# The last expert stage: output scaling moved from ScalarE to VectorE, one part of the weight split moved to GpSimd, routing steps placed elsewhere

## Chip, cores and metric

The kernel runs on one core of a Trainium2 chip. The time is device microseconds of one launch. Before the change the median of three runs was 991.34 us (988.74 to 991.91).

## The reference

Four layers are added to `x` (4 x 512 x 256) in turn: attention, a top-1 mixture of experts, attention with projections, and an expert-choice mixture. The change is in the last:

```python
def _L1_ffn_ref(x, gate_w, w1, w2):       # n = 4, t = 512, d = 256, 8 experts
    k = int(EXPERT_CAP * t / NUM_EXPERTS)  # 128 tokens for each expert and sequence
    probs = jnp.transpose(jax.nn.softmax(jnp.einsum('ntd,de->nte', x, gate_w), axis=-1), (0, 2, 1))
    g, m = jax.lax.top_k(probs, k)
    xin = jax.vmap(lambda xb, mb: xb[mb])(x, m)
    h = jax.nn.gelu(jnp.einsum('nekd,edf->nekf', xin, w1))
    h = jnp.einsum('nekf,efd->nekd', h, w2)
    weighted = g[..., None] * h
    out = jnp.zeros((n * t, d), dtype=jnp.float32).at[flat_idx].add(weighted.reshape(-1, d))
    return out.reshape(n, t, d).astype(jnp.bfloat16)
x = x + _L1_ffn_ref(_layernorm(x, axis=-1), L1_ffn_gate_w, L1_ffn_w1, L1_ffn_w2)
```

## The kernel before

`moe_top_k` goes through 16 turns (N): the 8 experts for sequences 0 and 1, then the 8 again for sequences 2 and 3. In a turn TensorE makes the hidden values (48 matmuls in each half, L1852: the weights' and the tokens' high and low parts give three products), transposes the next turn's tokens, and then makes the outputs of two sequences (24 matmuls for each, L1884). ScalarE applies gelu and casts the next turn's weights to their high parts, 1 MB at a time, and scales the outputs (L1787). VectorE subtracts to get the low parts (L1910, L1915), and GpSimd does some of the second ones (L1759); GpSimd also issues the gathers of tokens and the scatters of scaled outputs. During turns 1 to 5 VectorE picks, in 16 rounds of three instructions, the tokens of sequences 2 and 3, and turn 6 (DONE_IN) finishes that choice with small TensorE steps between the matmuls. The next turn's first matmul waits for the low part of the first half of the weights, its second half for that of the second.

Of the kernel before, what the change touches and what calls it, by code (L numbers as in the profile page):

```python
# [1623 lines left out]
def moe_top_k(nc, m, dram):  # L1624

    with ExitStack() as ctx:
# [61 lines left out]
        ps_x = m.ps_max[:, 0].rearrange("p (c n) -> p c n", c=DC)  # L1688
        ps_sel = m.ps_max[:, 1]
        DONE_IN = E - 2  # L1690
        LOW_ON_POOL = (2, 4, 5)
        ROUNDS_IN = {1: (0, 1, 4), 2: (4, 5, 7), 3: (7, 8, 11), 4: (11, 12, 15), 5: (15, 16, 16)}

        with nc.Block(no_gpsimd_drain=True) as block:

# [77 lines left out]

            @block.scalar
            def _(act):
                def weights_high(i, part):

                    act.wait_ge(w_in[part], 16 * (i + 1))
                    cols = slice(part * HALF, (part + 1) * HALF)
                    nc.scalar.copy(wr[i % 2][0][:, cols], wf[:, cols]).then_inc(w_hi[part], 1)  # L1780

                def weighted(i, b):

                    if b == 0 and i >= 2:
                        act.wait_ge(y_added[i % 2], 16 * GB * (i // 2))
                    act.wait_ge(y_full, GB * i + b + 1)
                    nc.scalar.activation(ys[:, i % 2, b], y_bank[b][:, 0:D], ACT.Identity, scale=m.gate_w[:, GB * (i // E) + b, i % E:i % E + 1]).then_inc(y_copied, 1)  # L1787

                def split_high(i):

                    act.wait_ge(x_full, i + 1)
                    nc.scalar.copy(xt[:, 0], ps_x).then_inc(x_high, 1)

                split_high(0)
                nc.scalar.activation(gelu_first[:], m.ident[:, 0:1], ACT.Gelu_apprx_tanh)
                act.wait_ge(m.root_ready, B)
                for j in range(TB):
                    n = TB * (B - 1) + j
                    ins = nc.scalar.activation(ln.xn[B - 1][:, j], x[:, n], ACT.Identity, bias=m.neg_mean[:, n:n + 1], scale=m.rstd[:, n:n + 1])
                ins.then_inc(m.xl_ready, 1)  # L1800
                for i in range(N):
                    for q in range(PAIRS):
                        act.wait_ge(h_full, PAIRS * i + q + 1)
                        bank = m.ps_st[:, q].rearrange("p (f w) -> p f w", f=2)
                        nc.scalar.activation(hr[:, 0, 2 * q:2 * q + 2], bank, ACT.Gelu_apprx_tanh)  # L1805
                        wait_from(act, h_split, PAIRS * (i - 1) + q + 1)
                        nc.scalar.activation(hf[:, q], bank, ACT.Gelu_apprx_tanh).then_inc(h_copied, 1)  # L1807
                    if i + 1 < N:
                        split_high(i + 1)
                    for b in range(GB):  # L1810
                        if i + 1 < N:
                            weights_high(i + 1, b)
                        weighted(i, b)
                    if i == 0:
                        act.wait_ge(m.max_off, 2)
                        nc.scalar.activation(sel.prob, sel.work, ACT.Exp).then_inc(m.exp_done, 1)

            @block.tensor
            def _(pe):
# [17 lines left out]
                    ins.then_inc(x_full, 1)  # L1837

                turn(0)
                for _ in range(3):  # L1840
                    pe.matmul(m.ps_st[:, 0, 0:P], m.ident[:], m.ident[:], start=True, stop=True)
                terms = ((0, 0), (1, 0), (0, 1))
                for i in range(N):
# [3 lines left out]
                    for fc in range(FC):  # L1847
                        if i and fc % 2 == 0:
                            pe.wait_ge(h_copied, PAIRS * (i - 1) + fc // 2 + 1)
                        for c in range(DC):  # L1850
                            for wp, xp in terms:
                                ins = pe.matmul(m.ps_st[:, fc // 2, fc % 2 * W:(fc % 2 + 1) * W], wr[k][wp][:, c * F + fc * P:c * F + (fc + 1) * P], xt[:, xp, c],  # L1852
                                                start=(c == 0 and (wp, xp) == (0, 0)), stop=(c == DC - 1 and (wp, xp) == (0, 1)))
                        if fc % 2:
                            ins.then_inc(h_full, 1)
                        if i == 0 and fc == 4:
                            turn_tiles(0)
                        if i == 1 and fc == 4:
                            pe.wait_ge(m.picks_ready, 3)
                            for j in range(2):  # L1860
                                ins = pe.transpose(ps_sel[0:ROWS, T // 2 + j * P:T // 2 + (j + 1) * P], sel.prob_j[:, j].rearrange("p h b e -> p (h b e)"), m.ident[:])
                            ins.then_inc(picks_turned, 1)
                        if i == DONE_IN and fc == 1:
                            pe.wait_ge(m.picks_ready, 4)
                            pe.transpose(ps_sel[:, 0:ROWS], sel.best, m.ident[0:ROWS, 0:ROWS])
                            pe.transpose(ps_sel[:, ROWS:2 * ROWS], sel.best_tok, m.ident[0:ROWS, 0:ROWS]).then_inc(picks_turned, 1)
                        if i == DONE_IN and fc == 5:
                            pe.wait_ge(m.picks_ready, 5)
                            for what in range(2):
                                ins = pe.matmul(ps_sel[:, T // 2 + what * GB * E:T // 2 + (what + 1) * GB * E], m.turned[:], sel.picks[:, what, 1], start=True, stop=True)  # L1870
                            ins.then_inc(picks_turned, 1)
                    if i + 1 < N:
                        turn(i + 1)
                    if i == 0:
# [2 lines left out]
                    for b in range(GB):  # L1877
                        if i:
                            pe.wait_ge(y_copied, GB * (i - 1) + b + 1)
                        for fc in range(FC):  # L1880
                            if b == 0:
                                pe.wait_ge(h_split, PAIRS * i + fc // 2 + 1)
                            for hp, wp in terms:
                                ins = pe.matmul(y_bank[b][:, 0:D], hr[:, hp, fc, b * P:(b + 1) * P], wr[k][wp][:, HALF + fc * D:HALF + (fc + 1) * D],  # L1884
                                                start=(fc == 0 and (hp, wp) == (0, 0)), stop=(fc == FC - 1 and (hp, wp) == (0, 1)))
                        ins.then_inc(y_full, 1)
                        if i == 0 and b == 0:
                            pe.wait_ge(m.xt_copied, B + 1)
# [11 lines left out]
            def _(dve):  # L1900
# [11 lines left out]
                def second_low(i):  # L1912

                    dve.wait_ge(w_hi[1], i + 1)
                    dve.tensor_tensor(wr[i % 2][1][:, HALF:], wf[:, HALF:], wr[i % 2][0][:, HALF:].bitcast(F32), ALU.subtract).then_inc(w_lo[1], 1)  # L1915

                def keep_tiles(c):

                    dve.wait_ge(m.xt_full, B + c)
# [2 lines left out]
                def rounds(r0, r1):  # L1922

                    for r in range(r0, r1):
                        pick(dve, chain, sel, r)
                    if r0 < r1 == ROUNDS:
                        dve.tensor_scalar(sel.best_tok, sel.best_at, m.row_base[:, 1:2], None, ALU.add).then_inc(m.picks_ready, 1)

                def total(b):
# [9 lines left out]
                for i in range(N):  # L1939
                    for q in range(PAIRS):  # L1940
# [4 lines left out]
                        if i == 1 and q == 2:  # L1945
                            dve.wait_ge(picks_turned, 1)
                            chain.link(dve.tensor_copy(sel.rows[:, 0], ps_sel[0:ROWS, T // 2:T]))
                        if i == DONE_IN and q == 1:
                            dve.wait_ge(picks_turned, 2)
                            dve.tensor_copy(sel.picks, ps_sel[:, 0:2 * ROWS].rearrange("p (w h n) -> p w h n", w=2, h=2)).then_inc(m.picks_ready, 1)  # L1950
                        if i == DONE_IN and q == 2:
                            dve.wait_ge(picks_turned, 3)
                            other = [ps_sel[:, T // 2 + what * GB * E:T // 2 + (what + 1) * GB * E] for what in range(2)]
                            better_half(dve, chain, m, sel, 1, other).then_inc(routed, 1)
                    if i + 1 < N:
                        split_x(i + 1)
                    if i == 0:
                        keep_tiles(1)
                        first_low(1)
                        dve.wait_ge(m.logits_full, 1)  # L1960
                        chain.link(dve.tensor_copy(m.logits[:, NT - TB:], ps_sel[:, 0:TB * E].rearrange("p (n e) -> p n e", e=E)))
                        lg = m.logits[:, GT:]
                        chain.link(dve.tensor_reduce(sel.top, lg, AX.X, ALU.max))
                        dve.tensor_tensor(sel.work, lg, sel.top.unsqueeze(2).to_broadcast([P, GT, E]), ALU.subtract).then_inc(m.max_off, 1)
                    if i in ROUNDS_IN:
                        rounds(*ROUNDS_IN[i][0:2])
                    if i and i + 1 < N:
                        first_low(i + 1)
                    if i + 1 < N and i + 1 not in LOW_ON_POOL:
                        second_low(i + 1)  # L1970
                    if i == 0:
                        dve.wait_ge(m.exp_done, 2)
                        weights_for_rows(dve, chain, sel).then_inc(m.picks_ready, 1)
# [147 lines left out]
```

## Time and profile before

| what | before |
|---|---|
| median of three runs | 991.34 us |
| profiled execution | 991.91 us, span 990.1 us |
| TensorE matmul busy | 903.0 us (91%) |
| VectorE busy | 635.6 us (64%) |
| ScalarE busy | 562.9 us (57%) |
| GpSimd busy | 342.6 us (35%) |

The span is the stretch from the first to the last instruction of the profiled execution. The busy shares are averages over four layers; the stage with the change takes about the last 210 us of the span. Its first hidden matmul (L1852) starts at 782.00 us and its last output matmuls end at 980.4 us.

### The profile page before, as it was taken

The page shows a single profiled execution, that of the slowest core. Times are in us where ns is not written, and L with a number is a line of the kernel's source. Part 1 is how long each engine was busy: PE and PEld are TensorE (multiplying, and loading weights), DVE is VectorE, ACT ScalarE, POOL GpSimd, SP SyncE. Part 2 cuts the span into 40 slices and gives each one's busy share as a digit, 9 for nine tenths or more (in the row PEclk, how much of TensorE's full clock was granted, in tenths as well). Part 3 has the DMA queues.
Part 4 walks back from the last instruction along what each step waited for, and adds up shares of the span by engine and source line. Part 5 has one row for each costly group of instructions (what it writes and reads, how often), then busy time and mean ns, then how long its engine had stood idle before and what let it go on. Part 6 is the DMA issues. An engine that isn't in the chain of part 4 may idle for free.

```text
span 990.1 us, 17716 instructions
## 1 busy us (share of the span) xinstructions
PE 903.0 (91%) x6852; PEld 619.3 (63%) x6852; DVE 635.6 (64%) x1097; ACT 562.9 (57%) x837; POOL 342.6 (35%) x351
## 2 busy tenths in 40 slices
PE   4289999999898999999879998899989799999997
PEld 4133344444658999999753443334444699999997
DVE  7578989998450111111597784788869679866685
ACT  2138877778242323323324785676757577777883
POOL 7696664000001223222240402300102537867541
PEclk9559999999788999999986998999999999999999
DMA  7879482501449999997673526343002457778875
GB/s 263 180 216 221 107 198 71 97 4 63 167 170 404 366 338 346 331 348 266 160 197 67 133 46 119 120 86 69 4 23 88 139 164 219 221 232 235 276 209 146
DMA packets 57223, 176.03 MB, mean 178 GB/s; under 512 B 8480, under 2 KB 30368, under 8 KB 44416
## 3 DMA queue, kind: packets, MB, share of 16 engines
q1 hardware_dynamic: 40928, 139.26, 46.9%
q0 software_dynamic: 13008, 29.37, 10.9%
q10 hardware_dynamic: 3216, 6.43, 1.8%
q8 instruction: 47, 0.77, 0.3%
q14 instruction: 24, 0.20, 0.1%
HBM read 133.48 MB, written 40.50 MB: 176 GB/s over the span
## 4 chain that ended last, share of the span: by engine, by line
PE 36%; DVE 10%; ACT 3%; issue 2%; POOL 1%; DMA 0%; ACTq 0%; POOLq 0%; DVEq 0%
PE ps_ring L1852 8%; PE ps_out L880 6%; PE ps_ring L861 5%; PE ps_misc L1884 3%; PE ps_out L1884 3%; DVE a_row_max L1138 3%; PE ps_ring L846 3%; PE ps_misc L773 1%; PE ps_misc L736 1%; PE ps_misc L719 1%; PE ps_misc L711 1%; ACT a_probs L1007 1%; ACT e_hr L1805 1%; DVE x_res L1046 1%; ACT e_hf L1807 0%
## 5 line engine op out<-in xcount | busy, mean ns | idle before, releaser
L1138 DVE TENSOR_REDUCE a_row_max<-ps_ring 128x2 f32<-128x1024 f32 x256 | 308.3, 1222 | 73.6 <-PE ps_ring L846 72.2
L1007 ACT ACTIVATE a_probs<-ps_ring 128x1024 f32<-128x1024 f32 x256 | 261.3, 1023 | 104.4 <-PE ps_ring L861 101.9
L880 PE MATMUL ps_out<-a_probs,a_vaug 128*32 128x256 f32 x2048 | 168.2, 402 | 2.0 <-ACT a_out_sb L1013 1.3
L846 PE MATMUL ps_ring<-a_ka,a_qa 52*128 52x512 f32 (+1 forms) x512 | 123.3, 483 | 29.9 <-DMA a_ka<-scratch_k_scr 18.8
L861 PE MATMUL ps_ring<-a_qa,a_ka 56*128 56x512 f32 (+1 forms) x512 | 132.7, 515 | 3.6 <-DVE a_row_max L1138 3.1
L1440 ACT ACTIVATE e_hid<-ps_ring,e_wts 128x128 f32<-128x128 f32 x184 | 52.3, 370 | 116.9 <-PE ps_ring L1528 55.5
L861 PEld LDWEIGHTS ps_ring<-a_qa,a_ka 56*128 56x128 f32 (+1 forms) x512 | 49.4, 189 | 97.0 <-issue 68.4
L846 PEld LDWEIGHTS ps_ring<-a_ka,a_qa 52*128 52x128 f32 (+1 forms) x512 | 52.8, 204 | 63.4 <-ACT a_probs L1007 21.3
L880 PEld LDWEIGHTS ps_out<-a_probs,a_vaug 128*32 128x32 f32 x2048 | 41.0, 109 | 79.8 <-issue 75.5
L1528 PEld LDWEIGHTS ps_ring<-e_xst,e_wts 128*128 128x128 f32 x736 | 88.1, 196 | 2.1 <-issue 1.0
L1528 PE MATMUL ps_ring<-e_xst,e_wts 128*128 128x128 f32 x736 | 88.3, 280 | 0.6 <-DVE e_xst L1609 0.6
L1540 PE MATMUL ps_ring<-e_wts,e_hid 128*128 128x256 f32 x368 | 83.7, 381 | 0.5 <-ACT e_hid L1440 0.5
L1540 PEld LDWEIGHTS ps_ring<-e_wts,e_hid 128*128 128x128 f32 x368 | 68.1, 190 | 9.7 <-ACT e_hid L1440 1.2
L1753 POOL DMA_INDIRECT scratch_acc<-e_ys,token x30 | 61.4, 2046 | 36.0 <-DMA scratch_acc<-e_ys,token 15.2
L1942 DVE TENSOR_TENSOR e_hr<-e_hf,e_hr 128x512 fp32r<-128x512 f32 x64 | 43.8, 695 | 34.4 <-ACT e_hf L1807 29.2
L1387 POOL DMA_INDIRECT scratch_ys<-e_ys,e_to_row x23 | 22.8, 990 | 123.3 <-DVE e_ys L1618 123.3
L1618 DVE TENSOR_TENSOR e_ys<-ps_ring,e_wts 128x256 f32<-128x256 f32 x23 | 9.8, 425 | 75.8 <-PE ps_ring L1540 75.8
L1615 DVE TENSOR_TENSOR e_xst<-ps_misc,rms_t 128x256 f32<-128x256 f32 x22 | 9.3, 425 | 76.3 <-PE ps_misc L1505 76.3
L1805 ACT ACTIVATE e_hr<-ps_ring 128x512 fp32r<-128x512 f32 x64 | 38.4, 600 | 30.8 <-PE ps_ring L1852 30.8
L1852 PE MATMUL ps_ring<-e_xt,a_ka 128*128 128x256 f32 x384 | 49.1, 287 | 1.4 <-DVE e_xt L1905 0.8
L1852 PEld LDWEIGHTS ps_ring<-e_xt,a_ka 128*128 128x128 f32 x384 | 47.4, 194 | 2.0 <-issue 1.0
L1852 PE MATMUL ps_ring<-e_xt,a_qa 128*128 128x256 f32 x384 | 47.3, 282 | 0.2
(316 smaller groups left out, 1373.5 us busy)
## 6 DMA issues: line engine op xcount, KB each, us to landing
a_probs<-in_w SPq DMA_DIRECT2D x32, 1024.0 KB
e_wts<-in_w SPq DMA_DIRECT2D x23, 1156.0 KB
e_wts<-in_w SPq DMA_DIRECT2D x23, 1024.0 KB
a_qa<-scratch_q_scr SPq DMA_DIRECT2D x28, 384.0 KB, 8.9
a_ka<-scratch_k_scr SPq DMA_DIRECT2D x28, 384.0 KB, 7.3
scratch_q_scr<-a_qst POOLq DMA_DIRECT2D x36, 256.0 KB, 3.4
scratch_k_scr<-a_kst POOLq DMA_DIRECT2D x9, 512.0 KB, 11.8
scratch_q_scr<-a_qst SPq DMA_DIRECT2D x12, 256.0 KB, 3.4
```

Source lines behind the costliest of these rows:

```text
L846: ins = pe.matmul(to[:, par], qa[rows, b % 2, g, p, qt * P:(qt + 1) * P], ka[rows, b % 2, g, p], start=True, stop=True)
L861: ins = pe.matmul(to[:, par], ka[rows, b % 2, g, p, kc * P:(kc + 1) * P], qa[rows, b % 2, g, p], start=True, stop=True)
L880: ins = pe.matmul(m.ps_out[VW * h:VW * (h + 1), cols], vaug[:, b % NV, kc, HG * g + h], probs[:, t % 3, h, cols], start=(kc == 0 and half ...
L1007: nc.scalar.activation(probs[:, t % 3, 2 * half:2 * half + 2], unit("s", n), ACT.Exp, scale=HD ** -0.5).then_inc(exp_done, 1)
L1138: dve.tensor_reduce(row_max[:, s % 3, qt, :, p], unit("m", n), AX.X, ALU.max).then_inc(mx_read, 1)
L1440: nc.scalar.activation(hid[:, k, fc], m.ps_st[:, 2 * k + half, q * P:(q + 1) * P], ACT.Silu, bias=wts[:, k, w1_cols + FC * D + fc:w1_cols ...
L1528: ins = pe.matmul(m.ps_st[:, 2 * k + half, q * P:(q + 1) * P], wts[:, k, c * F + fc * P:c * F + (fc + 1) * P], xst[:, k, c], start=(c == 0 ...
L1540: ins = pe.matmul(m.ps_max[:, k, 0:D], hid[:, k, fc], wts[:, k, w1_cols + fc * D:w1_cols + (fc + 1) * D], start=(fc == 0), stop=(fc == FC ...
L1753: pool.indirect_dma_start(dram["acc"], bass.IndirectOffsetOnAxis(m.token[:, e, b0 + b:b0 + b + 1], 0), ys[:, i % 2, b], None, compute_op=A ...
L1805: nc.scalar.activation(hr[:, 0, 2 * q:2 * q + 2], bank, ACT.Gelu_apprx_tanh)
L1852: ins = pe.matmul(m.ps_st[:, fc // 2, fc % 2 * W:(fc % 2 + 1) * W], wr[k][wp][:, c * F + fc * P:c * F + (fc + 1) * P], xt[:, xp, c], start ...
L1884: ins = pe.matmul(y_bank[b][:, 0:D], hr[:, hp, fc, b * P:(b + 1) * P], wr[k][wp][:, HALF + fc * D:HALF + (fc + 1) * D], start=(fc == 0 and ...
```

## The change

ScalarE no longer scales the outputs: VectorE does it, that of sequence 0 after the low part of the first half, that of sequence 1 after the place of the second. ScalarE casts both weight halves one after the other. GpSimd makes the second low part of turns 2 to 6, where it made that of turns 2, 4 and 5. At most one selection round (in turn 1) stands ahead of the first low part. The small steps that finish the choice in turn 6 come later: the transposes after the last group of hidden matmuls, the reordering matmuls within the output matmuls of the first sequence, and the comparison on VectorE after the split of the next tokens. Eight idle matmuls instead of three stand before the first turn.

```diff
-        LOW_ON_POOL = (2, 4, 5)
-        ROUNDS_IN = {1: (0, 1, 4), 2: (4, 5, 7), 3: (7, 8, 11), 4: (11, 12, 15), 5: (15, 16, 16)}
+        LOW_ON_POOL = range(2, 7)
+        ROUNDS_IN = {1: (0, 1, 4), 2: (4, 4, 7), 3: (7, 7, 10), 4: (10, 10, 13), 5: (13, 13, 16)}
...
-                def weights_high(i, part):
-
-                    act.wait_ge(w_in[part], 16 * (i + 1))
-                    cols = slice(part * HALF, (part + 1) * HALF)
-                    nc.scalar.copy(wr[i % 2][0][:, cols], wf[:, cols]).then_inc(w_hi[part], 1)
-
-                def weighted(i, b):
-
-                    if b == 0 and i >= 2:
-                        act.wait_ge(y_added[i % 2], 16 * GB * (i // 2))
-                    act.wait_ge(y_full, GB * i + b + 1)
-                    nc.scalar.activation(ys[:, i % 2, b], y_bank[b][:, 0:D], ACT.Identity, scale=m.gate_w[:, GB * (i // E) + b, i % E:i % E + 1]).then_inc(y_copied, 1)
+                def weights_high(i):
+
+                    for part in range(2):
+                        act.wait_ge(w_in[part], 16 * (i + 1))
+                        cols = slice(part * HALF, (part + 1) * HALF)
+                        nc.scalar.copy(wr[i % 2][0][:, cols], wf[:, cols]).then_inc(w_hi[part], 1)
...
                     if i + 1 < N:
                         split_high(i + 1)
-                    for b in range(GB):
-                        if i + 1 < N:
-                            weights_high(i + 1, b)
-                        weighted(i, b)
+                        weights_high(i + 1)
...
-                for _ in range(3):
+                for _ in range(8):
                     pe.matmul(m.ps_st[:, 0, 0:P], m.ident[:], m.ident[:], start=True, stop=True)
...
-                        if i == DONE_IN and fc == 1:
+                        if i == DONE_IN and fc == 7:
                             pe.wait_ge(m.picks_ready, 4)
...
-                        if i == DONE_IN and fc == 5:
-                            pe.wait_ge(m.picks_ready, 5)
-                            for what in range(2):
-                                ins = pe.matmul(ps_sel[...], m.turned[:], sel.picks[:, what, 1], start=True, stop=True)
-                            ins.then_inc(picks_turned, 1)
...
+                            if i == DONE_IN and b == 0 and fc == 3:
+                                pe.wait_ge(m.picks_ready, 5)
+                                for what in range(2):
+                                    ins = pe.matmul(ps_sel[...], m.turned[:], sel.picks[:, what, 1], start=True, stop=True)
+                                ins.then_inc(picks_turned, 1)
...
+                def weighted(i, b):
+                    if b == 0 and i >= 2:
+                        dve.wait_ge(y_added[i % 2], 16 * GB * (i // 2))
+                    dve.wait_ge(y_full, GB * i + b + 1)
+                    dve.tensor_scalar(ys[:, i % 2, b], y_bank[b][:, 0:D], m.gate_w[:, GB * (i // E) + b, i % E:i % E + 1], None, ALU.mult).then_inc(y_copied, 1)
...
-                        if i == DONE_IN and q == 1:
+                        if i == DONE_IN and q == 2:
                             dve.wait_ge(picks_turned, 2)
...
-                        if i == DONE_IN and q == 2:
-                            dve.wait_ge(picks_turned, 3)
-                            other = [...]
-                            better_half(dve, chain, m, sel, 1, other).then_inc(routed, 1)
                     if i + 1 < N:
                         split_x(i + 1)
...
                         first_low(1)
+                        weighted(0, 0)
...
+                    if i == DONE_IN:
+                        dve.wait_ge(picks_turned, 3)
+                        other = [...]
+                        better_half(dve, chain, m, sel, 1, other).then_inc(routed, 1)
                     if i in ROUNDS_IN:
                         rounds(*ROUNDS_IN[i][0:2])
                     if i and i + 1 < N:
                         first_low(i + 1)
+                    if i:
+                        weighted(i, 0)
                     if i + 1 < N and i + 1 not in LOW_ON_POOL:
                         second_low(i + 1)
+                    weighted(i, 1)
```

## Rows read from the trace of the kernel before

**Rows 1.** Chain of waits in order of time: start us, us, what.
```profile
822.75 2.30 DVE a_qa L1910
...
825.10 5.99 PE ps_ring L1852 x48
...
837.25 5.98 PE ps_ring L1852 x48
...
933.77 5.63 PE ps_ring L1852 x48
...
945.50 5.70 PE ps_ring L1852 x48
```

**Rows 2.** Timeline of TensorE in turn 6: start us, us, instruction, idle before.
```profile
866.75 0.62 PE L1870 MATMUL ps_ring<-e_picks,turned 128*128 128x16 f32 x4 [0.63 <-DVE e_picks L1950]
```

**Rows 3.** Timeline of GpSimd in turn 5, in the same columns.
```profile
849.06 4.76 POOL L1759 TENSOR_TENSOR a_qa<-a_probs,a_qa 128x2048 fp32r<-128x2048 f32 x1 [0.55 <-ACT a_qa L1780]
...
858.97 5.80 POOL L1753 DMA_INDIRECT scratch_acc<-e_ys,token x1 [0.30 <-issue]
```

More of the change, by code:

```diff
@@ L1866, in _ @@
                             pe.transpose(ps_sel[:, ROWS:2 * ROWS], sel.best_tok, m.ident[0:ROWS, 0:ROWS]).then_inc(picks_turned, 1)
-                        if i == DONE_IN and fc == 5:
-                            pe.wait_ge(m.picks_ready, 5)
-                            for what in range(2):
-                                ins = pe.matmul(ps_sel[:, T // 2 + what * GB * E:T // 2 + (what + 1) * GB * E], m.turned[:], sel.picks[:, what, 1], start=True, stop=True)
-                            ins.then_inc(picks_turned, 1)
                     if i + 1 < N:
@@ L1885, in _ @@
                                                 start=(fc == 0 and (hp, wp) == (0, 0)), stop=(fc == FC - 1 and (hp, wp) == (0, 1)))
+                            if i == DONE_IN and b == 0 and fc == 3:
+                                pe.wait_ge(m.picks_ready, 5)
+                                for what in range(2):
+                                    ins = pe.matmul(ps_sel[:, T // 2 + what * GB * E:T // 2 + (what + 1) * GB * E], m.turned[:], sel.picks[:, what, 1], start=True, stop=True)
+                                ins.then_inc(picks_turned, 1)
                         ins.then_inc(y_full, 1)
@@ L1925, in rounds @@
                         pick(dve, chain, sel, r)
-                    if r0 < r1 == ROUNDS:
+                    if r1 == ROUNDS:
                         dve.tensor_scalar(sel.best_tok, sel.best_at, m.row_base[:, 1:2], None, ALU.add).then_inc(m.picks_ready, 1)
@@ L1947, in _ @@
                             chain.link(dve.tensor_copy(sel.rows[:, 0], ps_sel[0:ROWS, T // 2:T]))
-                        if i == DONE_IN and q == 1:
+                        if i == DONE_IN and q == 2:
                             dve.wait_ge(picks_turned, 2)
                             dve.tensor_copy(sel.picks, ps_sel[:, 0:2 * ROWS].rearrange("p (w h n) -> p w h n", w=2, h=2)).then_inc(m.picks_ready, 1)
-                        if i == DONE_IN and q == 2:
-                            dve.wait_ge(picks_turned, 3)
-                            other = [ps_sel[:, T // 2 + what * GB * E:T // 2 + (what + 1) * GB * E] for what in range(2)]
-                            better_half(dve, chain, m, sel, 1, other).then_inc(routed, 1)
                     if i + 1 < N:
@@ L1964, in _ @@
                         dve.tensor_tensor(sel.work, lg, sel.top.unsqueeze(2).to_broadcast([P, GT, E]), ALU.subtract).then_inc(m.max_off, 1)
+                    if i == DONE_IN:
+                        dve.wait_ge(picks_turned, 3)
+                        other = [ps_sel[:, T // 2 + what * GB * E:T // 2 + (what + 1) * GB * E] for what in range(2)]
+                        better_half(dve, chain, m, sel, 1, other).then_inc(routed, 1)
                     if i in ROUNDS_IN:
```

## The prediction

> TensorE bounds this stage. From turn 7 on it has no gaps: the hidden matmuls of one turn start at 933.77 us and those of the next at 945.50, 11.73 us later, whatever the other engines do [rows 1]. Taking the scaling off ScalarE therefore gives nothing there, and adding two operations of about half a microsecond to VectorE should cost nothing.
>
> What can be won lies in turns 1 to 6. In turns 2, 3 and 4 the next turn's first matmul waits for VectorE's first low part, which a selection round of about 1.5 us precedes: 822.75 + 2.30 = 825.05, and TensorE starts at 825.10; the turn takes 837.25 - 825.10 = 12.15 us [rows 1]. Without that round TensorE is the bound again, so three turns give back 12.15 - 11.73 = 0.42 us each, 1.3 us together. Turn 1 keeps its round and should gain some 0.2 us from ScalarE's earlier start. In turn 6 TensorE idles 0.63 us for the picks [rows 2]; placed later, the step should find them ready: 0.6 us. The longer idle run before the first turn is hidden behind a later wait for the last layer norm. The scatters of turn 14 come about 1.6 us later, which the loading of the sums should just absorb. Sum: 1.3 + 0.2 + 0.6, some 2.1 us, or a little more.
>
> The strongest way to the other side is GpSimd. Its five subtractions now stand in consecutive turns; one of 4.76 us, with two gathers and two scatters, fills about 11.7 us, a whole turn, and a single scatter has taken 5.80 us beside VectorE's long subtractions [rows 3]. If two such scatters fall into turns 2 to 5, the low part of the second half comes some 2.5 us late each time and the kernel ends at 994.3 us.
>
> I predict 989.0 us, between 986.2 and 992.3. The gain is close to the edge of 0.3%: faster 0.32, within 0.3% 0.51, slower 0.17.

## The result and the profile after

The changed kernel takes 997.11 us (median of 19 runs, 990.2 to 1003.54), the kernel before 991.41 us beside it (19 runs, 986.45 to 998.57). The ratio is 1.0054, with a 95% interval of 1.0034 to 1.0076: slower by about 5.4 us.

The profiled execution took 996.11 us, span 994.1 us. This is its page for the groups that moved: engine, what it did, busy time and mean, and the idle time before it with what ended most of it.

```profile
span 994.1 us, 17733 instructions
...
PE 902.0 (91%) x6862; PEld 622.1 (63%) x6862; DVE 650.1 (65%) x1127; ACT 549.4 (55%) x805; POOL 357.6 (36%) x353
...
L1753 POOL DMA_INDIRECT scratch_acc<-e_ys,token x30 | 66.4, 2212 | 46.4 <-DVE e_ys L1912 30.7
...
L1939 DVE TENSOR_TENSOR e_hr<-e_hf,e_hr 128x512 fp32r<-128x512 f32 x64 | 47.1, 758 | 25.9 <-ACT e_hf L1801 24.3
```

TensorE's busy time over the whole kernel is 902.0 us against 903.0. The three layers ahead are in both sums, so the loss has to be looked for in the stage itself. There the same operations of GpSimd (scatter) and VectorE (L1939, which was L1942) have become longer: 2212 ns against 2046, 758 against 695.

The next fence is the timeline of TensorE after (start, duration, instruction, and in brackets the idle time before and what ended it). It answers to [rows 1] and [rows 2]; L1843 is the hidden matmul, L1827 the transposes of the next tokens, L1870 the output matmul.

```profile
832.34 5.86 PE L1843 MATMUL ps_ring<-e_xt,a_ka 128*128 128x256 f32 x48
838.03 0.60 PE L1827 MATMUL ps_ring<-ident,a_probs 128*128 128x128 f32 x4
840.29 3.07 PE L1870 MATMUL ps_out<-a_ka,e_hr 128*128 128x256 f32 x24 [1.66 <-DVE e_hr L1939]
...
853.48 3.06 PE L1870 MATMUL ps_out<-a_qa,e_hr 128*128 128x256 f32 x24 [1.15 <-DVE e_hr L1939]
...
866.11 0.24 PE L1856 MATMUL ps_ring<-ident,e_best 32*128 32x32 f32 x1 [1.05 <-DVE e_best_tok L1924]
...
868.29 0.51 PE L1875 MATMUL ps_ring<-e_picks,turned 128*128 128x16 f32 x4
...
872.98 5.86 PE L1843 MATMUL ps_ring<-e_xt,a_qa 128*128 128x256 f32 x48
881.66 1.12 PE L1827 MATMUL ps_ring<-ident,a_probs 128*128 128x128 f32 x4 [2.82 <-DMA a_probs<-scratch_xl,token]
882.43 5.44 PE L1870 MATMUL ps_out<-a_qa,e_hr 128*128 128x256 f32 x24
...
890.54 5.87 PE L1843 MATMUL ps_ring<-e_xt,a_ka 128*128 128x256 f32 x48
```

The wait for the picks (0.63 us in [rows 2]) is gone. In its place stand waits of 1.66 and 1.15 us in turns 4 and 5, one of 1.05 us in turn 6 (for the row numbers that belong to the picks, L1924), and in turn 7 one of 2.82 us for the gathered tokens of turn 8. The length of each turn, from the first hidden matmul of one to that of the next on the same timeline, and the whole stage from turn 0's transposes to the first of the closing matmuls that place the last outputs:

| turn | before | after |
|---|---|---|
| 1 | 12.73 | 12.32 |
| 2 | 12.14 | 11.90 |
| 3 | 12.15 | 12.34 |
| 4 | 12.15 | 13.68 |
| 5 | 11.84 | 13.18 |
| 6 | 13.58 | 13.78 |
| 7 | 11.79 | 17.56 |
| 8 to 15 together | 93.63 | 93.67 |
| whole stage | 200.36 | 208.67 |

So the stage is 8.31 us longer in these two executions: turns 3 to 6 add 3.26 us, turn 7 adds 5.77, and turns 1 and 2 give 0.65 back. The three layers ahead, whose code is the same, were 4.3 us shorter in the execution after (the transposes start at 775.54 us against 779.88). Such shifts come from one execution to the next, and so the stage is compared by itself below.

Turn 7 has two parts. These are stretches of the after trace (bounds, length, busy time and instructions of PE, PEld, DVE, ACT and POOL, granted clock, DMA share, GB/s).

```profile
878.80:881.66 2.86, 0.04 (x1) 0.00 (x0) 1.16 (x2) 1.08 (x2) 2.48 (x2) 0.86 1.00 363
881.66:884.00 2.34, 2.34 (x11) 2.34 (x12) 0.56 (x1) 1.18 (x2) 0.98 (x1) 0.50 0.87 174
884.00:886.00 2.00, 2.00 (x12) 2.00 (x11) 0.89 (x2) 2.00 (x2) 1.42 (x1) 0.50 0.08 31
```

TensorE is idle for 2.8 us, and then works at a granted clock of 0.50, the 1.2 GHz level: 24 output matmuls take 5.44 us where they take 3.07 elsewhere, the transposes 1.12 instead of 0.60. Together 2.82 + 2.37 + 0.52 = 5.7 us, the whole excess of the turn.

### The profile page after: what moved, and what is told of

Its sections match the earlier page's. It is cut to its first block, busy times and chain, and to the rows that moved or that the text cites. A ratio compares the mean times of both kernels' runs of the same rounds, so it can differ in the third digit from the quotient of the medians.

```text
span 994.1 us, 17733 instructions
## 1 busy us (share of the span) xinstructions
PE 902.0 (91%) x6862; PEld 622.1 (63%) x6862; DVE 650.1 (65%) x1127; ACT 549.4 (55%) x805; POOL 357.6 (36%) x353
## 4 chain that ended last, share of the span: by engine, by line
PE 34%; DVE 10%; ACT 3%; issue 2%; DMA 2%; POOL 1%; SPq 0%; POOLq 0%; DVEq 0%; ACTq 0%
PE ps_out L880 6%; PE ps_ring L1843 6%; PE ps_ring L861 5%; PE ps_out L1870 4%; PE ps_misc L1870 4%; DVE a_row_max L1138 3%; PE ps_ring L846 3%; PE ps_misc L773 1%; PE ps_misc L736 1%; DMA a_probs<-scratch_xl,token 1%; DVE e_hr L1939 1%; PE ps_misc L719 1%; PE ps_misc L711 1%; ACT a_probs L1007 1%; DVE e_best_at L183 1%
## 5 line engine op out<-in xcount | busy, mean ns | idle before, releaser
L880 PE MATMUL ps_out<-a_probs,a_vaug 128*32 128x256 f32 x2048 | 166.0, 397 | 2.0 <-ACT a_out_sb L1013 1.3
L1753 POOL DMA_INDIRECT scratch_acc<-e_ys,token x30 | 66.4, 2212 | 46.4 <-DVE e_ys L1912 30.7
L1939 DVE TENSOR_TENSOR e_hr<-e_hf,e_hr 128x512 fp32r<-128x512 f32 x64 | 47.1, 758 | 25.9 <-ACT e_hf L1801 24.3
L1843 PE MATMUL ps_ring<-e_xt,a_ka 128*128 128x256 f32 x384 | 47.5, 282 | 0.2 <-DVE a_ka L1901 0.2
L1843 PE MATMUL ps_ring<-e_xt,a_qa 128*128 128x256 f32 x384 | 47.1, 281 | 0.0
L476 POOL CAST a_qst<-a_qx 128x512 fp32r<-128x512 f32 x13 | 8.3, 638 | 106.4 <-ACT a_qx L950 84.6
```

Source lines behind the costliest of these rows:

```text
L880: ins = pe.matmul(m.ps_out[VW * h:VW * (h + 1), cols], vaug[:, b % NV, kc, HG * g + h], probs[:, t % 3, h, cols], start=(kc == 0 and half ...
L1753: pool.indirect_dma_start(dram["acc"], bass.IndirectOffsetOnAxis(m.token[:, e, b0 + b:b0 + b + 1], 0), ys[:, i % 2, b], None, compute_op=A ...
L1939: dve.tensor_tensor(hr[:, 1, 2 * q:2 * q + 2], hf[:, q], hr[:, 0, 2 * q:2 * q + 2].bitcast(F32), ALU.subtract).then_inc(h_split, 1)
```

## Why the tokens come late, and what makes turns 3 to 5 long: two readings of the traces

The timeline of GpSimd after, in turns 4 to 7, answers to [rows 3]:

```profile
843.11 3.14 POOL L1753 DMA_INDIRECT scratch_acc<-e_ys,token x1 [0.30 <-issue]
846.56 1.58 POOL L1753 DMA_INDIRECT scratch_acc<-e_ys,token x1 [0.30 <-issue]
847.59 5.18 POOL L1759 TENSOR_TENSOR a_qa<-a_probs,a_qa 128x2048 fp32r<-128x2048 f32 x1
...
860.79 5.17 POOL L1759 TENSOR_TENSOR a_ka<-a_probs,a_ka 128x2048 fp32r<-128x2048 f32 x1
870.74 2.21 POOL L1744 DMA_INDIRECT a_probs<-scratch_xl,token x1 [4.77 <-issue]
873.25 2.86 POOL L1744 DMA_INDIRECT a_probs<-scratch_xl,token x1 [0.30 <-issue]
```

And that of VectorE, at the same times:

```profile
842.48 2.27 DVE L1901 TENSOR_TENSOR a_qa<-a_probs,a_qa 128x2048 fp32r<-128x2048 f32 x1
...
863.72 2.33 DVE L1924 TENSOR_SCALAR e_best_tok<-e_best_at,row_base 32x128 f32<-32x128 uint32 x1
...
869.68 0.18 DVE L204 TENSOR_TENSOR token<-e_token_f,ps_ring 128x16 uint32<-128x16 f32 x1
869.77 2.28 DVE L1901 TENSOR_TENSOR a_qa<-a_probs,a_qa 128x2048 fp32r<-128x2048 f32 x1
...
872.97 2.29 DVE L1906 TENSOR_TENSOR a_qa<-a_probs,a_qa 128x2048 fp32r<-128x2048 f32 x1 [0.53 <-ACT a_qa L1781]
```

And these are the same steps in the kernel before, from the timelines of VectorE, GpSimd and TensorE (L1852 starts turn 7):

```profile
868.46 0.18 DVE L204 TENSOR_TENSOR token<-e_token_f,ps_ring 128x16 uint32<-128x16 f32 x1
...
869.51 1.02 POOL L1744 DMA_INDIRECT a_probs<-scratch_xl,token x1 [4.73 <-PE ps_ring L1836]
870.84 0.98 POOL L1744 DMA_INDIRECT a_probs<-scratch_xl,token x1 [0.30 <-issue]
...
874.82 5.86 PE L1852 MATMUL ps_ring<-e_xt,a_qa 128*128 128x256 f32 x48
```

First reading, turn 7. The choice ends (L204) at 869.86 us, 3.1 us ahead of the start of turn 7; in the kernel before it ended at 868.64, 6.2 us ahead. GpSimd, idle for 4.77 us until then, issues the two gathers right beside VectorE's two long subtractions, and each gather ends 0.85 to 0.9 us after one of these: 872.95 behind 872.05, and 876.11 behind 875.26. Before, the same two took 1.02 and 0.98 us and were done at 871.82. TensorE starts on the tokens at 881.66, 5.55 us after the last issue, with the DMA engines full. So the last gather is issued 3.1 us behind the start of turn 7, where it was 3.0 us ahead of it: half of these 6.1 us is the later end of the choice, the other half the longer issue of the two gathers (6.25 us from the end of the choice, where it was 3.18).

Second reading, turns 3 to 5. The scatter at 843.11 begins during VectorE's subtraction, which ends at 844.75, and ends at 846.25, 1.5 us behind it. GpSimd's own subtraction then starts at 847.59, 1.57 us into turn 5, where the kernel before has it 0.34 us ahead of that turn's start (849.06 in [rows 3], turn 5 from 849.40). TensorE needs the result at the end of the hidden matmuls.

The rival explanations: VectorE, which now also scales, is simply overloaded; or the five subtractions of GpSimd in a row fill its queue by themselves and make everything late, turn 7 too. Each ratio below is to the kernel before, timed beside it.

## Experiments

### The gathers of turn 8 without the wait for the choice

```diff
                     if i == E:
-                        pool.wait_ge(routed, 1)
                         pool.wait_ge(m.xl_stored, 16 * (GB + 1))
+                        b0 = 0
+                    if i == E + 1:
+                        pool.wait_ge(routed, 1)
```

> The changed kernel, but the two gathers that fetch the tokens of turn 8 use the token numbers of sequences 0 and 1 and so need not wait for the late choice of the other two (this replaces which tokens the first expert gets in turn 8). Main theory: the choice, finished later, makes these gathers late; the 17.56 us of turn 7 (hidden matmuls 872.98 us to 890.54) fall to about 11.8, of which 2.8 us are the wait and 2.9 us the matmuls at a granted clock of 0.50 behind it, and the kernel gains about 5.8 us on the changed one: some 991 to 992 us, ratio to the kernel before about 1.000. Rival: GpSimd is late with its own queue and its subtractions, not with the choice; then turn 7 keeps at least 15 us and the ratio stays near 1.005.

Measured: 993.51 us, ratio 1.0032 (1.0010 to 1.0053). Its timeline of TensorE:

```profile
874.53 5.87 PE L1845 MATMUL ps_ring<-e_xt,a_qa 128*128 128x256 f32 x48
880.24 0.60 PE L1829 MATMUL ps_ring<-ident,a_probs 128*128 128x128 f32 x4
880.59 3.07 PE L1872 MATMUL ps_out<-a_qa,e_hr 128*128 128x256 f32 x24
```

There is no wait ahead of the transposes and no slow clock behind them: turn 7 is 11.80 us, and the stage 202.61 instead of 208.67 us. Turns 3 to 5 keep their excess (12.48, 13.57, 12.99). The loss of turn 7 is thus due to the gathers' wait for the choice. The kernel's time fell less than by the expected 5.8 us: the ratio moved by 0.0022, about 2 us, between two comparisons with intervals of 0.002 on either side. In this run the last of the two gathers is issued at 871.60 us, 2.9 us ahead of turn 7.

### GpSimd's subtractions back at turns 2, 4 and 5

```diff
-        LOW_ON_POOL = range(2, 7)
+        LOW_ON_POOL = (2, 4, 5)
```

> The changed kernel with GpSimd's second low parts back at turns 2, 4 and 5 only, VectorE making those of 3 and 6. Main theory: two causes stand beside each other, GpSimd's full queue (turns 3 to 5 take 12.34, 13.68 and 13.18 us) and the late choice (turn 7, 17.56 us). Here turn 4 falls back to about 12.2 us, but VectorE now has 13 us of work in turn 5, so the choice comes no earlier and turn 7 keeps 15 us or more: the kernel stays slower than before by 2 to 5 us, ratio 1.002 to 1.006. Rival: the five subtractions in a row cause all of it, turn 7 too; then turns 3 to 7 are each near 12 us and the kernel is at 988 to 991 us, ratio below 1.000.

Measured: 996.77 us, ratio 1.0071 (1.0043 to 1.0100), stage 205.61 us. The ratio is a little above the expected 1.002 to 1.006. Turns 4 and 5 fall to 11.91 and 11.83 us, turn 3 is 13.69, turn 7 still 16.06. The row of five subtractions is not what makes turn 7 late: the choice ends 3.1 us ahead of that turn here too. Without it VectorE has one subtraction more beside the scalings and three rounds in turn 3, and there TensorE waits 1.74 us for VectorE. Timeline of TensorE in turn 7:

```profile
881.30 1.12 PE L1827 MATMUL ps_ring<-ident,a_probs 128*128 128x128 f32 x4 [2.64 <-DMA a_probs<-scratch_xl,token]
882.07 4.13 PE L1870 MATMUL ps_out<-a_qa,e_hr 128*128 128x256 f32 x24
```

The granted clock is 0.50 from 881.30 to 883.00 us, so it fell in this execution as well. It came back earlier: the transposes and the output matmuls took 1.6 us more than at 1.00, where the changed kernel's took 2.9 us more.

### The kernel before with five subtractions on GpSimd

```diff
-        LOW_ON_POOL = (2, 4, 5)
+        LOW_ON_POOL = range(2, 7)
```

> The kernel before with one part of the change: GpSimd makes the second low parts of turns 2 to 6. Main theory: GpSimd's queue (a subtraction, two gathers, two scatters, stretched while VectorE subtracts) is longer than a turn, so turns 3 to 5 grow from 12.15, 12.15 and 11.84 us to some 13.2 each, while turn 7 stays at 11.8 because the choice keeps its place: ratio about 1.003, 993 to 995 us. Rival: VectorE, loaded with the scaling, causes the loss of turns 3 to 5 in the changed kernel; then these turns stay near 12.1 here and the ratio is at 1.000.

Measured: 993.26 us, ratio 1.0031 (1.0010 to 1.0052), stage 203.61 us. The ratio is as expected, its reason is not: turns 3 to 5 stay at 12.08, 12.15 and 11.89 us, and turn 6 grows from 13.58 to 16.93. The timelines of GpSimd, VectorE and TensorE there:

```profile
860.07 5.16 POOL L1759 TENSOR_TENSOR a_ka<-a_probs,a_ka 128x2048 fp32r<-128x2048 f32 x1
...
862.05 4.34 DVE L1942 TENSOR_TENSOR e_hr<-e_hf,e_hr 128x512 fp32r<-128x512 f32 x2 [2.90 <-ACT e_hf L1807]
866.31 0.21 DVE L1950 COPY e_picks<-ps_ring 128x64 f32<-128x64 f32 x1
...
866.57 0.62 PE L1870 MATMUL ps_ring<-e_picks,turned 128*128 128x16 f32 x4 [2.43 <-DVE e_picks L1950]
...
868.67 1.05 PE L1836 MATMUL ps_ring<-ident,a_probs 128*128 128x128 f32 x4
869.37 4.17 PE L1884 MATMUL ps_out<-a_ka,e_hr 128*128 128x256 f32 x24
```

Two operations of VectorE that take 0.69 us each are not done until 866.39, 1.2 us after GpSimd's subtraction ends (865.23). The picks stand behind them, and TensorE waits 2.43 us for these, 1.80 more than in the kernel before. The rest of the growth is the clock: from 868.57 to 871.00 us it is granted at 0.50, and the transposes and output matmuls take 1.05 and 4.17 us, not 0.60 and 3.07. So five subtractions do not overfill GpSimd's queue; the one in turn 6 holds up VectorE at the place where the choice is made.

### The choice back in its old place in the changed kernel

```diff
-        ROUNDS_IN = {1: (0, 1, 4), 2: (4, 4, 7), 3: (7, 7, 10), 4: (10, 10, 13), 5: (13, 13, 16)}
+        ROUNDS_IN = {1: (0, 1, 4), 2: (4, 5, 7), 3: (7, 8, 11), 4: (11, 12, 15), 5: (15, 16, 16)}
...
-                        if i == DONE_IN and fc == 7:
+                        if i == DONE_IN and fc == 1:
...
-                            if i == DONE_IN and b == 0 and fc == 3:
+                        if i == DONE_IN and fc == 5:
...
-                        if i == DONE_IN and q == 2:
+                        if i == DONE_IN and q == 1:
...
-                    if i == DONE_IN:
+                        if i == DONE_IN and q == 2:
```

> The changed kernel with the selection rounds and the steps that finish the choice in turn 6 put back where the kernel before has them; scaling on VectorE and five subtractions on GpSimd stay. Main theory: the gathers of turn 8 are issued before the long subtractions of turn 6 end and arrive in time, turn 7 falls from 17.56 to about 11.8 us; turns 3 to 5 keep their loss of about 3 us: 991 to 993 us, ratio 0.999 to 1.003. Rival: turn 7 is late for another reason (the gathers' packets behind the weight loads, or GpSimd's queue); it then keeps 15 us or more and the ratio is near 1.005.

Measured: 992.08 us, ratio 1.0011 (0.9988 to 1.0034), stage 201.73 us. Turn 7 is 11.64 us, as expected. Turns 3 to 5 are 12.09, 12.09 and 11.83 us, which was not: with five subtractions and the scaling on VectorE they have no excess, so that belongs to the placing of the rounds. Turn 6 takes 15.37 us, with a wait of 2.42 us for the picks as in the run before, but here the granted clock stays at 1.00 behind it.

### The scaling on VectorE alone

The kernel before with only this of the change (and the two casts in a row, and the eight idle matmuls):

```diff
-                nc.scalar.activation(ys[:, i % 2, b], y_bank[b][:, 0:D], ACT.Identity, scale=m.gate_w[...]).then_inc(y_copied, 1)
+                    dve.tensor_scalar(ys[:, i % 2, b], y_bank[b][:, 0:D], m.gate_w[...], None, ALU.mult).then_inc(y_copied, 1)
```

> The kernel before with the scaling of the outputs on VectorE, both casts in a row on ScalarE and the longer idle run, and nothing else of the change (subtractions of GpSimd at turns 2, 4 and 5, selection in its old place). Main theory: moving the scaling costs nothing; what costs is the fifth subtraction in turn 6 and the choice that ends late. Every turn from 2 on is within 0.3 us of the kernel before, from turn 0's transposes to the last placing matmuls 199.5 to 201 us (before 200.36), ratio 0.998 to 1.001. Rival: VectorE, busier by two scalings a turn, is what makes the changed kernel slow; then turns 3 to 5 are longer than 12.5 us, the stretch is above 203 us and the ratio above 1.003.

Measured: 992.15 us against 988.64 beside it, ratio 1.0021 (0.9988 to 1.0055), which leaves open whether there is a small loss. The stage takes 200.40 us against 200.36. Turn 1 is shorter (12.32 us for 12.73) and turn 3 longer (12.64 for 12.15), the latter by more than the expected 0.3 us. The overloaded VectorE is not the explanation of the changed kernel's turns 4 to 7.

### The rounds alone back in their old turns

```diff
-        ROUNDS_IN = {1: (0, 1, 4), 2: (4, 4, 7), 3: (7, 7, 10), 4: (10, 10, 13), 5: (13, 13, 16)}
+        ROUNDS_IN = {1: (0, 1, 4), 2: (4, 5, 7), 3: (7, 8, 11), 4: (11, 12, 15), 5: (15, 16, 16)}
...
-                    if r1 == ROUNDS:
+                    if r0 < r1 == ROUNDS:
```

> The changed kernel with the selection rounds alone back in their old turns (one of them ahead of the first low part again, the last one in turn 5); the finishing steps stay late in turn 6. Main theory: turns 3 to 5 lose their excess, as VectorE's first low part no longer runs while GpSimd issues a scatter and GpSimd's subtraction starts in time: about 12.1 us each against 12.34, 13.68 and 13.18; but the finishing steps alone keep the gathers of turn 8 late, so turn 7 stays above 14.5 us with a stretch of granted clock at 0.50 in it: ratio 1.002 to 1.005. Rival: the gathers are late because the rounds end late; then turn 7 falls to 11.8 us and the ratio is at or below 1.001.

Measured: 993.90 us, ratio 1.0048 (1.0021 to 1.0074), stage 202.17 us. Turns 3 to 5 are 12.16, 12.08 and 11.84 us. In its timeline of GpSimd the scatters are short again and the subtraction starts in time, 0.7 us ahead of turn 5:

```profile
845.58 1.72 POOL L1753 DMA_INDIRECT scratch_acc<-e_ys,token x1 [0.30 <-issue]
847.60 1.58 POOL L1753 DMA_INDIRECT scratch_acc<-e_ys,token x1 [0.30 <-issue]
849.43 5.15 POOL L1759 TENSOR_TENSOR a_qa<-a_probs,a_qa 128x2048 fp32r<-128x2048 f32 x1 [0.24 <-ACT a_qa L1781]
```

Turn 7 keeps its wait, though the rounds end earlier; the finishing steps alone make the gathers late. Timeline of TensorE, and the stretches around the wait:

```profile
883.54 0.66 PE L1827 MATMUL ps_ring<-ident,a_probs 128*128 128x128 f32 x4 [2.86 <-DMA a_probs<-scratch_xl,token]
883.95 3.07 PE L1870 MATMUL ps_out<-a_qa,e_hr 128*128 128x256 f32 x24
```

```profile
880.70:883.54 2.84, 0.00 (x0) 0.00 (x1) 1.11 (x2) 1.08 (x2) 2.42 (x2) 1.00 1.00 369
883.54:886.00 2.46, 2.46 (x21) 2.46 (x22) 0.69 (x1) 1.77 (x2) 0.98 (x1) 1.00 0.89 190
```

After a gap as long as that of the changed kernel (2.86 against 2.82 us) the granted clock stayed at 1.00, the 2.4 GHz level, and turn 7 took 14.87 us, not 17.56. The stretch at 0.50 that was expected did not come. Against the run with rounds and finish both in the old place, which differs from this one in the late finish alone, turn 6 is 2.5 us shorter (12.85 against 15.37) and turn 7 is 3.2 us longer (14.87 against 11.64).

## Why the prediction was wrong

The forecast was 989.0 us, a small gain; the changed kernel takes 997.11 us, outside the range of 986.2 to 992.3, and is slower by 0.54%.

**The main cause.** In turn 6 the last steps that choose the tokens of sequences 2 and 3 were moved behind the hidden matmuls, so that TensorE would not wait for them. But the gathers of turn 8 wait for the choice. It now ends 3.1 us ahead of turn 7 instead of 6.2, the two gathers then run beside VectorE's long subtractions and take 2.21 and 2.86 us instead of about 1.0, and the tokens come 2.82 us too late for the transposes of turn 7. Behind that gap TensorE ran at a granted clock of 0.50 for some 5 us, which cost 2.9 us more. That turn took 17.56 us instead of 11.79. With the gathers alone freed from the wait (they then fetched tokens of sequences 0 and 1), turn 7 took 11.80 us and the stage, all 16 turns together, fell from 208.67 to 202.61 us, against 200.36 before. With only the selection rounds put back and the late finish kept, the wait was still 2.86 us. With rounds and finish both put back, turn 7 took 11.64 us and the kernel 992.08 us, ratio 1.0011 (0.9988 to 1.0034), no longer clear of the kernel before. The second cause is the order of the rounds, which no longer stand ahead of VectorE's subtraction for the first half of the next turn's weights: turns 3 to 5 took 39.20 us together instead of 36.14, and 36.08 with the rounds alone put back.

**The later finish of the choice in turn 6, forecast to give 0.6 us because the step would find the picks ready.** This is the step that failed. The sum looked only at who waits before the step and put nothing for who waits for its result. The price was 3 us in turn 7, and 5.8 in the execution whose clock fell. Nor did the changed kernel get the 0.6 us: its turn 6 took 13.78 us instead of 13.58, with a wait of 1.05 us for the row numbers of the picks. The operation that makes them takes 0.28 us in the kernel before and took 2.33 us here, held until GpSimd's subtraction of turn 6 ended. With the rounds in their old turns this wait is gone and turn 6 takes 12.85 us. Put back to its old place with the five subtractions kept, the finish cost more in turn 6 than that, 15.37 us, as TensorE then waited 2.42 us for the picks beside the fifth subtraction. So in this kernel the late finish saves 2.5 us in turn 6 and costs 3.2 in turn 7, before any loss of clock.

**Turns 2, 3 and 4, forecast to give back 0.42 us each once no round precedes that subtraction of VectorE.** Turn 2 gave 0.24. Turns 3 and 4 lost 0.19 and 1.53 us. The round's 1.5 us ahead of VectorE's subtraction had kept it off GpSimd's scatters. Without it they overlap; a scatter takes 3.13 to 3.65 us instead of 1.7, GpSimd's subtraction starts some 2 us later in the turn, and TensorE waits 1.66 us in turn 4 and 1.15 in turn 5 ahead of the output matmuls. With the round back in front the scatters took 1.72 and 1.58 us and the wait was gone. Ahead of the output matmuls of turn 4 two things came late, and both hang on GpSimd's subtraction, which ended at 839.59 us. The weight load waited for it, and the matmul then for a VectorE operation held up beside it (2.78 us instead of 0.69, from 837.36 to 840.14). TensorE, free since 838.63, started at 840.29.

The Trainium skill describes such an exclusion in "SBUF — State Buffer", section "Who interferes with whom": a VectorE instruction with two inputs in SBUF and a GpSimd instruction that reads SBUF exclude each other, and the later one blocks for the whole of the first. The trace agrees for this operation, which ended 0.55 us behind GpSimd's subtraction. The same section infers that VectorE's two-input operations do not hold up the DMAs that GpSimd issues. Here they did: with a long subtraction of VectorE under way, a scatter took 3.13 to 3.65 us and a gather 2.21 to 2.86, and each ended 0.85 to 1.5 us behind that subtraction. The measurement decides.

**The rival, GpSimd with five subtractions in turns 2 to 6 and stretched scatters, 994.3 us.** Its side was right, and so was its mechanism for turns 3 to 5: stretched scatters made GpSimd's subtraction late. It put 2.5 us on each of two turns; turns 3 to 5 together lost 3.1 us. A slower kernel had been given a chance of 0.17, which was too small. The count of work was not the reason. With the five subtractions alone in the kernel before, turns 3 to 5 stayed at 12.08, 12.15 and 11.89 us. There the cost fell into turn 6 (16.93 us instead of 13.58), where the subtraction held up VectorE ahead of the picks and the clock fell behind the gap. Turn 7, the main loss, was in no rival.

**The scaling moved to VectorE, forecast to give nothing from turn 7 on and to cost nothing.** This held in the sum: with it alone the stage took 200.40 us against 200.36 (turn 1 shorter by 0.41 us, turn 3 longer by 0.49), and turns 8 to 15 of the changed kernel 93.67 us against 93.63. The time of that run, ratio 1.0021 (0.9988 to 1.0055), can't rule out a cost of some microseconds.

**The small terms.** Turn 1 gained 0.41 us (0.2 forecast). The longer idle run was hidden: from the transposes to turn 1 it takes 20.24 us against 20.35. The later scatters of turn 14 were absorbed: from the closing matmuls to the end of the span it takes 9.9 us in both kernels.

**What stays open.** The two profiled stages differ by 8.31 us, the medians by 5.7. Of the 8.31, some 2.9 us are the stretch at the lower clock behind the gap in turn 7. Five profiled executions had a TensorE gap of 2.4 to 2.9 us in turn 6 or 7. The granted clock fell to 0.50 behind those of 2.43, 2.64 and 2.82 us and stayed at 1.00 behind those of 2.42 and 2.86, so the length of the gap does not tell which. What does was not found, and how often the changed kernel's executions have the fall was not measured. If only some do, this is part of the difference. It also blurs single stages: 1.6 us of the stage with three subtractions on GpSimd (205.61 us) and about as much of the one with five in the kernel before (203.61) are this clock. The other layers, which began the stage between 775.5 and 781.2 us with the same code, blur the whole times. No run had the late finish alone in the kernel before, with its three subtractions.

## What to carry to other kernels

Moving a small step later takes it off the engine that waited for it, but follow its result too: what is issued from it (here a gather, with its own issue time and 5.5 us of landing) may have had its slack in just that time. And an order of operations on VectorE can be good because of what it keeps apart on another engine; before removing what seems only to delay a long two-input operation, lay the GpSimd timeline beside it and see what the earlier start will overlap. Parts of such a change should be tried one at a time, and judged over several turns: here the late finish saved time in turn 6 (0.7 us against the kernel before, with the rounds left alone) and cost 3 us one turn later.

## What the runs showed of the hardware

GpSimd's gathers and scatters were held up by a VectorE subtraction of two 128x2048 operands that was under way: 3.14, 2.86 and 2.21 us instead of 1.0 to 1.7, each ending 0.85 to 1.5 us behind the subtraction. A scatter that had begun shortly before such a subtraction was not stretched (1.57 us at 832.73, with VectorE's start at 832.92, with rounds and finish back in their old places). In the other direction one VectorE operation of 0.69 us took 2.78, and one of 0.28 us on 32 partitions took 2.33 (863.72 to 866.05, with GpSimd's subtraction ending at 865.96). The granted clock fell to 0.50 behind TensorE gaps of 2.43, 2.64 and 2.82 us in three executions and stayed at 1.00 behind gaps of 2.42 and 2.86 us in two others. Where it fell, it cost 1.6 to 2.9 us.
